# Cross-attention with a gated output: the opening stage reordered

## The chip, the cores and the metric

The kernel runs on one core of a Trainium2 chip. The metric is the device time of one execution in microseconds (us); lower is better. It is measured as the median of several runs.

## The reference

All tensors are float32. There are 16 batches of 112 rows (`x`, width 512) and 375 memory rows each (`ctx`, width 256). Cut to what matters:

```
memory_proj    = memory @ W_mem.T                        # (b, 375, 512)
scores         = hidden @ memory_proj.T / sqrt(512)
attn           = softmax(scores)
memory_context = attn @ memory_proj
gate           = sigmoid([hidden, memory_context] @ W_gate.T + b_gate)
fused          = hidden + gate * memory_context
out            = rmsnorm(fused) * norm_w
```

## The kernel before, in words

The kernel never forms `memory_proj`. It multiplies the queries with the weight first (`q = x W_mem`, 256 wide), takes `scores = q ctx^T`, and attends straight into the 256 wide memory (`a = attn ctx`). The gate's second half then needs the product of the two weights (`ww = W_mem^T W_gate2^T`), formed once, and the context is `a W_mem^T`.

Every float32 product that needs accuracy is made of three matmuls of a faster float type. A tensor is split in a high part (written by ScalarE with `high`, L345) and a low part (`whole - high`, written by VectorE with `low`, L454, or for later parts of `x` by GpSimd with `low_x`, L588). The helper `three` multiplies high by high (L213), low by high (L214) and high by low (L215), always in that order, so its first matmul waits until all parts are there.

The work is staged by hand. Each engine has one instruction stream in fixed order, and semaphores join them.

- Opening: the queries of group 0 (batches 0 to 3) in four depth slices `k`, into two banks (`p_q` and `p_aT`); the product of the weights in four slices `k` (into `p_ctx`); the scores of batches 0 and 1; the first transposes and the first `attend`.
- Loop over batches b = 1 to 15. On TensorE: `score(b + 1)`, `transpose_probs(b)`, the gate's logits from `x` for one tile of 128 output rows (`logits_from_x`, first half), `attend(b)`, the other half, `logits_from_a`, `context`. There are 14 tiles `t` in 15 steps; the step b = 8 has no tile. The queries of the groups 1 to 3 are made by `queries(g, e)`, for the two halves `e`: group 1 at the end of step 1 (e = 0) and within step 2 (e = 1), group 2 likewise in steps 5 and 6, and group 3 in step 8. Both halves go through one bank, `p_q`, so the second waits until VectorE has read the first (`q_ready`).
- VectorE in a step: `gate_context` of the tile before, `neg_row_max(b + 1)`, `read_probsT(b)`, `normalise(b + 1)`, `low_a(b)`, `output`, `low_memory(b + 2)`, `add_bias`. `low_a(b)` is what `logits_from_a` waits for.
- ScalarE in a step: `exponentials(b + 1)`, `square`, `high_memory(b + 2)`, `high_a(b)`, `high_x`, `tanh`. GpSimd: `fuse`, `root`, then the slices `low_x(g, k)` that `LOW_X_AT` puts in the step; the four slices of group 1 stand in step 1.
- SyncE issues nearly all transfers in one order. `load_memT(b)` loads the transposed memory of a batch in one of two raw buffers (`mem_t`); for b = 2 and later it waits until `low_memory(b - 2)` is done, and everything behind it in the queue waits with it. `load_x(1)` loads the raw `x` of group 1.

Of the kernel before, what the change touches and what calls it, by code (L numbers as in the profile page):

```python
# [11 lines left out]
P = 128  # L12
# [10 lines left out]
XN = 4  # L23
SCORE_SCALE = float(D) ** -0.5
# [3 lines left out]
HIGH_X_AT = {1: [(1, 0), (1, 1)], 2: [(2, 0)], 3: [(2, 1)], 5: [(3, 0)], 6: [(3, 1)]}  # L28
# [17 lines left out]
def build(nc: bass.Bass, xT, xN, memT, memN, w_mem, w_memT, w_gateT, vecs, out):  # L46
    with ExitStack() as ctx:
# [27 lines left out]
        mem_t = sb("mem_t", [P, 2, KE * M2])  # L75
# [33 lines left out]
        ld_memT = [sem(f"ld_memT{s}") for s in range(2)]  # L109
# [6 lines left out]
        wq_hi_ok, wq_lo_ok, x0_hi_ok, x0_lo_ok = (sem(n) for n in ("wq_hi_ok", "wq_lo_ok", "x0_hi_ok", "x0_lo_ok"))  # L116
# [94 lines left out]
        def _(pe):  # L211
# [16 lines left out]

            def product_of_weights(k):
                pe.wait_ge(wg2_lo_ok, k + 1)  # L230
                for e in range(KE):
                    mm = three(p_ww[e][:, :], wq_hi[:, k, e * P:(e + 1) * P], wq_lo[:, k, e * P:(e + 1) * P],
                               wg2_hi[:, k], wg2_lo[:, k], k == 0, k == KD - 1)
# [3 lines left out]
            def score(b):  # L237
                g, j = divmod(b, GROUP)
                pe.wait_ge(q_ready, KE * (g + 1))
                pe.wait_ge(memT_ready, b + 1)  # L240
                if b:
                    pe.wait_ge(exp_made, b)
                for e in range(KE):
                    cols = slice(e * M2, (e + 1) * M2)
                    mm = three(p_scores[0:N, 0:M2], q_hi[:, g % 2, e, j * N:(j + 1) * N],
                               q_lo[:, g % 2, e, j * N:(j + 1) * N],
                               mem_t_hi[:, b % 2, cols], mem_t_lo[:, b % 2, cols], e == 0, e == KE - 1)
# [20 lines left out]
            def logits_from_x(t, ks):  # L268
                rows = slice(P * t, P * (t + 1))
                if ks[0] == 0:  # L270
# [3 lines left out]
                    if t >= 2:  # L274
                        pe.wait_ge(biased, t - 1)
                for k in ks:
# [27 lines left out]
            for k in range(KD):  # L304
                pe.wait_ge(wq_lo_ok, k + 1)
                pe.wait_ge(x0_lo_ok, k + 1)
                for e, into in enumerate((p_q, p_aT)):
                    mm = q_part(0, e, k, into)
                    if k == KD - 1:
                        mm.then_inc(q_made, 1)  # L310
# [4 lines left out]
            score(1)  # L315
            pe.wait_ge(ident_ok, 1)
            transpose_probs(0)
            product_of_weights(3)
            attend(0)

            for b in range(1, B):
# [4 lines left out]
                if b in (2, 6):  # L326
                    queries(b // 4 + 1, 1)
                if t is not None:
                    logits_from_x(t, (0, 1))
                else:  # L330
                    queries(3, 0)
                attend(b)
                if t is not None:
                    logits_from_x(t, (2, 3))
                    logits_from_a(t)
                    context(t)
                else:
                    queries(3, 1)
                if b in (1, 5):
                    queries(b // 4 + 1, 0)  # L340

        @block.scalar
        def _(act):
# [3 lines left out]
            def high_memory(b):  # L347
                act.wait_ge(ld_memT[b % 2], 16 * (b // 2 + 1))
# [298 lines left out]
```

## Time and profile before

| what | value |
|---|---|
| median of 3 runs | 167.43 us (166.43 to 167.82) |
| the profiled execution | 166.39 us |
| its span, first to last instruction | 164.6 us |
| TensorE matmul busy | 150.9 us, 92% |
| VectorE busy | 91.3 us, 55% |
| ScalarE busy | 66.6 us, 40% |
| GpSimd busy | 45.2 us, 27% |

The span is what the trace shows; 1.8 us of the profiled execution lie around it. The profiled execution is 1.04 us under the median. Busy matmul time is pipelined time: a matmul's row begins every 0.2 us or so though each lasts 0.4 us, so TensorE's pauses are read from its start times and not from the share.

### The profile page before, as it was taken

The page shows a single profiled execution, that of the slowest core. Times are in us where ns is not written, and L with a number is a line of the kernel's source. Part 1 is how long each engine was busy: PE and PEld are TensorE (multiplying, and loading weights), DVE is VectorE, ACT ScalarE, POOL GpSimd, SP SyncE. Part 2 cuts the span into 40 slices and gives each one's busy share as a digit, 9 for nine tenths or more (in the row PEclk, how much of TensorE's full clock was granted, in tenths as well). Part 3 has the DMA queues.
Part 4 walks back from the last instruction along what each step waited for, and adds up shares of the span by engine and source line. Part 5 has one row for each costly group of instructions (what it writes and reads, how often), then busy time and mean ns, then how long its engine had stood idle before and what let it go on. Part 6 is the DMA issues. An engine that isn't in the chain of part 4 may idle for free.

```text
span 164.6 us, 2271 instructions
## 1 busy us (share of the span) xinstructions
PE 150.9 (92%) x808; PEld 130.9 (80%) x808; DVE 91.3 (55%) x167; ACT 66.6 (40%) x140; POOL 45.2 (27%) x61
## 2 busy tenths in 40 slices
PE   7899989299999999999999999999999999999910
PEld 7687877188888888888888889888888888888800
DVE  0797779116576667516465847455656555534411
ACT  3795496116336433444515161324242424221230
POOL 1000004904234383123317230022222222313131
PEclk9999999999999999999999999999999999999996
DMA  4999999930061556826044541650435240101101
GB/s 161 360 390 317 418 407 390 369 143 0 30 219 72 156 199 208 325 59 232 0 156 161 141 180 70 247 189 0 189 132 201 115 129 4 66 0 64 64 0 64
DMA packets 11098, 27.27 MB, mean 166 GB/s; under 512 B 1232, under 2 KB 2256, under 8 KB 11088
## 3 DMA queue, kind: packets, MB, share of 16 engines
q1 hardware_dynamic: 10800, 26.68, 44.8%
q10 hardware_dynamic: 288, 0.46, 0.8%
q8 instruction: 6, 0.10, 0.3%
q14 instruction: 4, 0.03, 0.1%
HBM read 23.46 MB, written 3.67 MB: 165 GB/s over the span
## 4 chain that ended last, share of the span: by engine, by line
PE 80%; POOL 5%; DVE 5%; ACT 3%; issue 2%; DMA 2%; POOLq 0%; ACTq 0%; DVEq 0%
PE p_aT L263 12%; PE p_logit L213 11%; PE p_logit L215 11%; PE p_logit L214 11%; PE p_ctx L215 4%; PE p_ctx L214 4%; PE p_ctx L213 4%; PE p_q L213 4%; POOL x_lo L588 4%; PE p_scores L213 3%; PE p_scores L214 3%; PE p_scores L215 3%; PE p_q L215 3%; PE p_q L214 3%; PE p_probsT L253 3%
## 5 line engine op out<-in xcount | busy, mean ns | idle before, releaser
L594 POOL TENSOR_TENSOR wg<-wg 128x512 f32<-128x512 f32 x14 | 18.0, 1288 | 70.0 <-DVE wg L506 70.0
L588 POOL TENSOR_TENSOR x_lo<-x_raw,x_hi 128x448 fp32r<-128x448 f32 x12 | 16.2, 1369 | 32.0 <-ACT x_hi L345 32.0
L263 PEld LDWEIGHTS p_aT<-wq,mem_n 128*128 128x128 f32 x192 | 23.9, 191 | 1.2
L390 ACT ACTIVATE wg<-wg 128x512 f32<-128x512 f32 x14 | 8.8, 631 | 38.2 <-DVE wg L501 38.2
L213 PE MATMUL p_logit<-wg_hi,x_hi 128*128 128x512 f32 x56 | 24.2, 433 | 0.0
L263 PE MATMUL p_aT<-wq,mem_n 128*128 128x112 f32 x192 | 23.8, 274 | 0.0
L215 PE MATMUL p_logit<-wg_lo,x_hi 128*128 128x512 f32 x56 | 22.1, 394 | 0.0
L214 PE MATMUL p_logit<-wg_hi,x_lo 128*128 128x512 f32 x56 | 21.9, 391 | 0.0
L363 ACT ACTIVATE probs<-p_scores,neg_max 112x375 f32<-112x375 f32 x16 | 9.2, 575 | 23.0 <-DVE neg_max L480 23.0
L454 DVE TENSOR_TENSOR aT_lo<-p_aT,aT_hi 128x224 fp32r<-128x224 f32 x16 | 6.3, 391 | 21.3 <-ACT aT_hi L345 21.3
L454 DVE TENSOR_TENSOR mem_t_lo<-mem_t,mem_t_hi 128x752 fp32r<-128x752 f32 x16 | 17.8, 1114 | 0.0
L213 PE MATMUL p_q<-x_hi,wq_hi 128*128 128x448 f32 x28 | 10.8, 387 | 4.4 <-POOL x_lo L588 3.2
L506 DVE SCALAR_TENSOR_TENSOR wg<-wg,p_ctx 128x512 f32<-128x512 f32 x14 | 9.6, 687 | 8.9 <-ACT wg L390 8.9
L501 DVE TENSOR_TENSOR wg<-p_logit,bw 128x512 f32<-128x512 f32 x14 | 9.6, 688 | 6.6 <-PE p_logit L215 6.5
L345 ACT ACTIVATE mem_t_hi<-mem_t 128x752 fp32r<-128x752 f32 x16 | 13.1, 817 | 0.0
L474 DVE SCALAR_TENSOR_TENSOR q_lo<-p_q,q_hi 128x448 fp32r<-128x448 f32 x7 | 4.4, 623 | 15.6 <-ACT q_hi L345 15.6
L512 DVE SCALAR_TENSOR_TENSOR wg<-wg,rstd,bw 128x512 f32<-128x512 f32 x14 | 10.9, 779 | 3.2 <-POOL rstd L601 3.1
L215 PEld LDWEIGHTS p_logit<-wg_lo,x_hi 128*128 128x128 f32 x56 | 10.5, 188 | 2.4
L213 PEld LDWEIGHTS p_logit<-wg_hi,x_hi 128*128 128x128 f32 x56 | 10.6, 189 | 1.4 <-DVE wg_lo L454 0.2
L214 PEld LDWEIGHTS p_logit<-wg_hi,x_lo 128*128 128x128 f32 x56 | 10.6, 190 | 1.3
L213 PE MATMUL p_scores<-mem_t_hi,q_hi 128*112 128x376 f32 x32 | 10.8, 337 | 0.8 <-issue 0.7
L480 DVE TENSOR_REDUCE neg_max<-p_scores 112x1 f32<-112x375 f32 x16 | 8.7, 546 | 4.8 <-PE p_scores L215 4.8
(72 smaller groups left out, 296.4 us busy)
## 6 DMA issues: line engine op xcount, KB each, us to landing
mem_n<-memN SPq DMA_DIRECT2D x16, 384.0 KB, 4.2
mem_t<-memT SPq DMA_DIRECT2D x16, 376.0 KB, 3.6
wg<-xN SPq DMA_DIRECT2D x14, 256.0 KB, 2.7
out<-wg SPq DMA_DIRECT2D x14, 256.0 KB, 2.0
x_raw<-xT SPq DMA_DIRECT2D x3, 896.0 KB, 6.4
wg<-w_gateT SPq DMA_DIRECT2D x4, 512.0 KB, 5.9
wq<-w_mem SPq DMA_DIRECT2D x4, 128.0 KB, 4.0
wc<-w_memT SPq DMA_DIRECT2D x1, 512.0 KB, 6.3
```

Of the source, the lines that this page charges most:

```text
L213: pe.matmul(out, w_hi, m_hi, start=first, stop=False)
L214: pe.matmul(out, w_lo, m_hi, start=False, stop=False)
L215: return pe.matmul(out, w_hi, m_lo, start=False, stop=last)
L263: mm = pe.matmul(p_aT[:, e * N:(e + 1) * N], mem_n[:, b % GROUP, t * E + e * P:t * E + (e + 1) * P], probsT[:, b % 2, t * N:(t + 1) * N], ...
L345: nc.scalar.activation(out, whole, ACT.Copy, scale=scale).then_inc(done, 1)
L363: nc.scalar.activation(probs[0:N, b % 2, 0:M], p_scores[0:N, 0:M], ACT.Exp, bias=neg_max[0:N, b % GROUP:b % GROUP + 1], accum_out=row_sum[ ...
L454: nc.vector.tensor_tensor(out, whole, f32(high), ALU.subtract).then_inc(done, 1)
L501: nc.vector.tensor_tensor(gated[:, t % 2], p_logit[t % 2][:, :], bw[:, 0], ALU.add).then_inc(biased, 1)
L506: nc.vector.scalar_tensor_tensor(out=gated[:, t % 2], in0=gated[:, t % 2], scalar=1.0, in1=p_ctx[t % 2][:, :], op0=ALU.add, op1=ALU.mult)\
L512: nc.vector.scalar_tensor_tensor(out=x_nat[:, t % XN], in0=x_nat[:, t % XN], scalar=rstd[:, t:t + 1], in1=bw[:, 1], op0=ALU.mult, op1=ALU. ...
L588: nc.gpsimd.tensor_tensor(x_lo[:, k, cols], x_raw[:, g % 2, k], f32(x_hi[:, k, cols]), ALU.subtract).then_inc(xs_lo_ok, 1)
L594: nc.gpsimd.tensor_tensor(x_nat[:, t % XN], x_nat[:, t % XN], gated[:, t % 2], ALU.add).then_inc(fused, 1)
```

## The change

1. Transfers: `memN(0)` goes ahead of the first half of the gate weight, the second half goes directly behind the first, and the bias and norm vectors (`bw`) go behind `load_x(1)` and `memT(3)`. The raw memory has three buffers in place of two (`RAW = 3`), so the waits for a free one begin at `memT(3)`.
2. TensorE's opening: the first queries go by term (`first_queries`): high by high for both halves, then low by high, then high by low, each behind a wait for its own operand. `product_of_weights` and `score` are split the same way: their low part of the moving operand has a wait of its own, ahead of the last matmuls only. The fourth slice of the weight product stands before the first transposes, and `score(1)` after them.
3. VectorE makes the high part of `x`'s first slice; ScalarE starts with the weight. The order of both engines in the opening is rewritten; `high_x(1, ...)` goes in step 1 directly behind `high_a(1)`.
4. Queries of groups 1 to 3: all in steps 2, 6 and 8 (`QUERIES_OF`), the first half between the first logits and `attend`, the second behind the second half of the logits from `x`. The second half goes into the idle logits bank (`SPARE_LOGIT`), so the wait for the reading of the first half is gone; in its place stand a wait on `biased`, waits for each slice of `x_lo`, and one on `q_ready` ahead of tile 7's logits.
5. VectorE in every step: `low_memory(b + 2)` goes ahead of `low_a(b)` (it stood behind `output`), and `output` goes behind the low parts of the queries.

```diff
-HIGH_X_AT = {1: [(1, 0), (1, 1)], 2: [(2, 0)], 3: [(2, 1)], 5: [(3, 0)], 6: [(3, 1)]}
+QUERIES_OF = {2: 1, 6: 2, 8: 3}
+SPARE_LOGIT = {1: 0, 2: 0, 3: 1}
+HIGH_X_AT = {2: [(2, 0)], 3: [(2, 1)], 5: [(3, 0)], 6: [(3, 1)]}
...
-                if b >= 2:
-                    sp.wait_ge(memT_ready, b - 1)
-                sp.dma_start(mem_t[:, b % 2], memT[b]).then_inc(ld_memT[b % 2], 16)
+                if b >= RAW:
+                    sp.wait_ge(memT_ready, b - RAW + 1)
+                sp.dma_start(mem_t[:, b % RAW], memT[b]).then_inc(ld_memT[b % RAW], 16)
...
             load_memT(1)
+            load_memN(0)
             sp.dma_start(wg[:, 0:2], w_gateT[:, 0:2]).then_inc(ld_wg1[0], 16)
+            sp.dma_start(wg[:, 2:KD], w_gateT[:, 2:KD]).then_inc(ld_wg1[1], 16)
             load_memT(2)
-            load_memN(0)
-            sp.dma_start(wg[:, 2:KD], w_gateT[:, 2:KD]).then_inc(ld_wg1[1], 16)
             load_memN(1)
             sp.dma_start(wc[:, :, :], w_memT).then_inc(ld_wc, 16)
-            sp.dma_start(bw[:, :, :], vecs).then_inc(ld_bw, 16)
             load_x(1)
             load_memT(3)
+            sp.dma_start(bw[:, :, :], vecs).then_inc(ld_bw, 16)
             load_memN(2)
...
+            def first_queries(k):
+                cols = slice(0, NG)
+                into = (p_q, p_aT)
+                pe.wait_ge(wq_hi_ok, k + 1)
+                if k:
+                    pe.wait_ge(x0_hi_ok, k)
+                else:
+                    pe.wait_ge(x00_hi_ok, 1)
+                for e in range(KE):
+                    pe.matmul(into[e][:, 0:NG], wq_hi[:, k, e * P:(e + 1) * P], x_hi[:, k, cols],
+                              start=(k == 0), stop=False)
+                pe.wait_ge(wq_lo_ok, k + 1)
+                for e in range(KE):
+                    pe.matmul(into[e][:, 0:NG], wq_lo[:, k, e * P:(e + 1) * P], x_hi[:, k, cols],
+                              start=False, stop=False)
+                pe.wait_ge(x0_lo_ok, k + 1)
+                for e in range(KE):
+                    mm = pe.matmul(into[e][:, 0:NG], wq_hi[:, k, e * P:(e + 1) * P], x_lo[:, k, cols],
+                                   start=False, stop=(k == KD - 1))
+                    if k == KD - 1:
+                        mm.then_inc(q_made, 1)
...
             def queries(g, e):
-                pe.wait_ge(xs_lo_ok, KD * g)
-                pe.wait_ge(q_ready, KE * g + e)
+                if e == 0:
+                    into = p_q
+                    pe.wait_ge(q_ready, KE * g)
+                else:
+                    into = p_logit[SPARE_LOGIT[g]]
+                    pe.wait_ge(biased, {1: 1, 2: 5, 3: 6}[g])
                 for k in range(KD):
-                    mm = q_part(g, e, k, p_q)
+                    if e == 0:
+                        pe.wait_ge(xs_lo_ok, KD * (g - 1) + k + 1)
+                    mm = q_part(g, e, k, into)
                 mm.then_inc(q_made, 1)
...
+                    if t == 7:
+                        pe.wait_ge(q_ready, KE * G)
...
             product_of_weights(2)
-            score(1)
+            product_of_weights(3)
             pe.wait_ge(ident_ok, 1)
             transpose_probs(0)
-            product_of_weights(3)
+            score(1)
             attend(0)
...
                 transpose_probs(b)
-                if b in (2, 6):
-                    queries(b // 4 + 1, 1)
                 if t is not None:
                     logits_from_x(t, (0, 1))
-                else:
-                    queries(3, 0)
+                if b in QUERIES_OF:
+                    queries(QUERIES_OF[b], 0)
                 attend(b)
                 if t is not None:
                     logits_from_x(t, (2, 3))
+                if b in QUERIES_OF:
+                    queries(QUERIES_OF[b], 1)
+                if t is not None:
                     logits_from_a(t)
                     context(t)
-                else:
-                    queries(3, 1)
-                if b in (1, 5):
-                    queries(b // 4 + 1, 0)
...
+                if b + 1 < B:
+                    normalise(b + 1)
+                if b + 2 < B:
+                    low_memory(b + 2)
+                if b in QUERIES_OF:
+                    low_q(QUERIES_OF[b], 0, p_q)
+                if b > 1:
+                    low_a(b)
+                if b in QUERIES_OF:
+                    low_q(QUERIES_OF[b], 1, p_logit[SPARE_LOGIT[QUERIES_OF[b]]])
                 if before is not None:
                     output(before)
-                if b + 2 < B:
-                    low_memory(b + 2)
                 if t is not None:
                     add_bias(t)
```

## Rows read from the trace of the kernel before

**Rows 1.** The page: busy us, share of the span and count of each engine.

```profile
PE 150.9 (92%) x808; PEld 130.9 (80%) x808; DVE 91.3 (55%) x167; ACT 66.6 (40%) x140; POOL 45.2 (27%) x61
```

**Rows 2.** Waits of TensorE: who waited for whom, us in total, times, longest.

```profile
PE p_q L213 <- POOL x_lo L588: 3.2, 1, 3.2
...
PE p_q L213 <- DVE x_lo L454: 0.7, 1, 0.7
PE p_scores L213 <- issue: 0.7, 1, 0.7
...
PE p_scores L213 <- DVE mem_t_lo L454: 0.2, 1, 0.2
```

**Rows 3.** Timeline at the start of the opening (start us, duration us, engine, what).

```profile
3.81 0.42 ACT L345 ACTIVATE wq_hi<-wq 128x256 fp32r<-128x256 f32 x1 [0.88 <-DMA wq<-w_mem]
...
4.13 0.56 ACT L345 ACTIVATE x_hi<-x_raw 128x448 fp32r<-128x448 f32 x1
...
4.72 0.62 DVE L454 TENSOR_TENSOR x_lo<-x_raw,x_hi 128x448 fp32r<-128x448 f32 x1
...
5.49 0.44 PE L213 MATMUL p_q<-x_hi,wq_hi 128*128 128x448 f32 x1 [0.74 <-DVE x_lo L454]
...
6.63 0.42 ACT L345 ACTIVATE wq_hi<-wq 128x256 fp32r<-128x256 f32 x1 [1.14 <-DMA wq<-w_mem]
...
10.83 0.39 PE L213 MATMUL p_ctx<-x_hi,wq_hi 128*128 128x512 f32 x1
```

**Rows 4.** Timeline, a low memory on VectorE and the next score.

```profile
20.20 0.94 DVE L454 TENSOR_TENSOR mem_t_lo<-mem_t,mem_t_hi 128x752 fp32r<-128x752 f32 x1
...
21.23 0.40 PE L213 MATMUL p_scores<-mem_t_hi,q_hi 128*112 128x376 f32 x1 [0.66 <-issue]
```

**Rows 5.** Two stages of the opening: busy us of each engine, clock, transfers' share, GB/s.

```profile
12.00:14.00 2.00, 2.00 (x11) 1.71 (x10) 1.95 (x4) 1.33 (x3) 0.00 (x0) 1.00 0.77 217
14.00:34.00 20.00, 16.00 (x87) 13.15 (x86) 12.42 (x24) 10.46 (x20) 6.14 (x4) 1.00 1.01 394
```

**Rows 6.** Timeline around the longest pause of TensorE.

```profile
25.80 1.79 ACT L345 ACTIVATE x_hi<-x_raw 128x896 fp32r<-128x896 f32 x2
...
26.90 6.14 POOL L588 TENSOR_TENSOR x_lo<-x_raw,x_hi 128x448 fp32r<-128x448 f32 x4 [25.43 <-ACT x_hi L345]
...
29.54 0.40 PE L215 MATMUL p_ctx<-wc_lo,aT_hi 128*128 128x512 f32 x1
33.10 0.47 PE L213 MATMUL p_q<-x_hi,wq_hi 128*128 128x448 f32 x1 [3.16 <-POOL x_lo L588]
```

**Rows 7.** Timeline, where the low memory meets GpSimd, and where it doesn't.

```profile
43.89 1.18 POOL L588 TENSOR_TENSOR x_lo<-x_raw,x_hi 128x448 fp32r<-128x448 f32 x1 [3.12 <-ACT x_hi L345]
43.97 1.90 DVE L454 TENSOR_TENSOR mem_t_lo<-mem_t,mem_t_hi 128x752 fp32r<-128x752 f32 x1
...
52.57 0.93 DVE L454 TENSOR_TENSOR mem_t_lo<-mem_t,mem_t_hi 128x752 fp32r<-128x752 f32 x1
```

**Rows 8.** Timeline of step 3 up to its logits from the attended memory.

```profile
46.56 0.33 PE L213 MATMUL p_scores<-mem_t_hi,q_hi 128*112 128x376 f32 x1
...
49.96 0.81 ACT L345 ACTIVATE mem_t_hi<-mem_t 128x752 fp32r<-128x752 f32 x1
...
50.94 1.16 POOL L588 TENSOR_TENSOR x_lo<-x_raw,x_hi 128x448 fp32r<-128x448 f32 x1
...
51.20 0.39 DVE L454 TENSOR_TENSOR aT_lo<-p_aT,aT_hi 128x224 fp32r<-128x224 f32 x1 [1.51 <-ACT aT_hi L345]
...
52.01 0.39 PE L213 MATMUL p_logit<-ww_hi,aT_hi 128*128 128x512 f32 x1
```

**Rows 9.** Timeline, second halves of the queries of the groups 1 and 3.

```profile
36.45 0.62 DVE L474 SCALAR_TENSOR_TENSOR q_lo<-p_q,q_hi 128x448 fp32r<-128x448 f32 x1 [7.08 <-ACT q_hi L345]
...
37.22 0.44 PE L213 MATMUL p_q<-x_hi,wq_hi 128*128 128x448 f32 x1
...
98.20 0.44 PE L213 MATMUL p_q<-x_hi,wq_hi 128*128 128x448 f32 x1 [0.24 <-DVE q_lo L474]
```

More of the change, by code:

```diff
@@ L108, in build @@
         ld_wc, ld_bw = sem("ld_wc"), sem("ld_bw")
-        ld_memT = [sem(f"ld_memT{s}") for s in range(2)]
+        ld_memT = [sem(f"ld_memT{s}") for s in range(RAW)]
         ld_memN = [sem(f"ld_memN{s}") for s in range(GROUP)]
@@ L238, in score @@
                 g, j = divmod(b, GROUP)
-                pe.wait_ge(q_ready, KE * (g + 1))
-                pe.wait_ge(memT_ready, b + 1)
+                rows = slice(j * N, (j + 1) * N)
+                pe.wait_ge(memT_hi_ready, b + 1)
                 if b:
@@ L244, in score @@
                     cols = slice(e * M2, (e + 1) * M2)
-                    mm = three(p_scores[0:N, 0:M2], q_hi[:, g % 2, e, j * N:(j + 1) * N],
-                               q_lo[:, g % 2, e, j * N:(j + 1) * N],
-                               mem_t_hi[:, b % 2, cols], mem_t_lo[:, b % 2, cols], e == 0, e == KE - 1)
+                    pe.wait_ge(q_ready, KE * g + e + 1)
+                    pe.matmul(p_scores[0:N, 0:M2], q_hi[:, g % 2, e, rows], mem_t_hi[:, b % 2, cols],
+                              start=(e == 0), stop=False)
+                    pe.matmul(p_scores[0:N, 0:M2], q_lo[:, g % 2, e, rows], mem_t_hi[:, b % 2, cols],
+                              start=False, stop=False)
+                pe.wait_ge(memT_ready, b + 1)
+                for e in range(KE):
+                    cols = slice(e * M2, (e + 1) * M2)
+                    mm = pe.matmul(p_scores[0:N, 0:M2], q_hi[:, g % 2, e, rows], mem_t_lo[:, b % 2, cols],
+                                   start=False, stop=(e == KE - 1))
                 mm.then_inc(scores_made, 1)
@@ L304, in _ @@
             for k in range(KD):
[L305 to L310, printed above, removed]
+                first_queries(k)
             product_of_weights(0)
@@ L421, in _ @@
                 high(ww_hi[:, e], p_ww[e][:, :], ww_hi_ok)
-            high_wg(3)
+            high_a(0)
+            act.wait_ge(ld_wc, 16)
+            high(wc_hi[:, :, :], wc[:, :, :], wc_hi_ok, 0.5)
             for b in range(1, B):
@@ L456, in low_memory @@
             def low_memory(b):
-                low(mem_t_lo[:, b % 2], mem_t[:, b % 2], mem_t_hi[:, b % 2], memT_hi_ready, b + 1, memT_ready)
+                low(mem_t_lo[:, b % 2], mem_t[:, b % RAW], mem_t_hi[:, b % 2], memT_hi_ready, b + 1, memT_ready)
             def low_wg2(k):
@@ L516, in _ @@
             nc.vector.memset(probs[:, :, M:], 0.0).then_inc(padded, 1)
+            dve.wait_ge(ld_x0[0], 16)
+            nc.vector.tensor_copy(x_hi[:, 0, 0:NG], x_raw[:, 0, 0]).then_inc(x00_hi_ok, 1)
             for k in range(KD):
                 low(wq_lo[:, k], wq[:, k], wq_hi[:, k], wq_hi_ok, k + 1, wq_lo_ok)
-                low(x_lo[:, k, 0:NG], x_raw[:, 0, k], x_hi[:, k, 0:NG], x0_hi_ok, k + 1, x0_lo_ok)
+                low(x_lo[:, k, 0:NG], x_raw[:, 0, k], x_hi[:, k, 0:NG],
+                    x0_hi_ok if k else x00_hi_ok, max(k, 1), x0_lo_ok)
             low_wg2(0)
             low_wg2(1)
-            low_memory(0)
             low_q(0, 0, p_q)
             low_q(0, 1, p_aT)
+            low_memory(0)
             low_wg2(2)
+            neg_row_max(0)
             low_wg2(3)
-            neg_row_max(0)
+            normalise(0)
             low_memory(1)
-            normalise(0)
-            neg_row_max(1)
             read_probsT(0)
             low_wg(0)
+            neg_row_max(1)
+            low_memory(2)
             normalise(1)
             low_wg(1)
-            low_memory(2)
+            low_wg(2)
             low_a(0)
-            dve.wait_ge(ld_bw, 16)
+            read_probsT(1)
+            low_wg(3)
             for b in range(1, B):
```

71 lines of the change are left out of this document (33 added, 38 removed).

## The prediction, made before the changed kernel ran

> **What bounds the kernel now.** I read four views, in this order. The page's engine lines come first: TensorE is busy 92% of the span, with no other engine above 55% [rows 1]. The reader is to see that the change can only win what TensorE loses in pauses, since it makes the same 808 matmuls. The view of TensorE's waits comes next. After the warm-up it names few pauses, and one is large: 3.2 us for GpSimd's `x_lo`; the rest is 0.7 before the first query, 0.7 before a score and 0.2 before another [rows 2], and 0.2 before a query [rows 9]. Then the timeline gives places and true sizes, because a matmul's row lasts longer than its pitch (0.20 us for 448 columns, 0.23 for 512, 0.17 for 376). Measured from start to start, less one pitch, the losses are: 0.33 at 16.30; 0.7 before 21.23 [rows 4]; 3.33 between 29.54 and 33.10 [rows 6]; 0.3 before the queries at 37.22, where `q_lo` ends at 37.07, and its repeat in step 6, at 75.11; 0.4 before 98.20 [rows 9]; 0.1 at 26.93. That is 5.5 us. The last view is the table by stage: from 14 to 34 us the transfers run at a full share (394 GB/s), so an opening transfer lands when the bytes ahead of it are through, and from 12 to 14 us the share was only 0.77 [rows 5]. That gap is SyncE waiting in `load_memT(2)`.
>
> **The start, by term.** Nothing of the first transfers is moved, so weight slice 2 still starts on ScalarE at 6.63, when it lands [rows 3]. Before, the first query waits for the whole chain weight high (3.81), x high (4.13 to 4.69), x low (4.72 to 5.34), and starts at 5.49 [rows 3]. Now its first pair needs only the two high parts. VectorE's copy has no row; its bounds are 0.35 and 0.62 us (the longer is the `x_lo` row of the same shape [rows 3]), and I take 0.5, as a copy reads one tensor. From 4.15 it ends near 4.65 and TensorE starts near 4.75. Slices 0 and 1 are 12 matmuls, 2.5 us, with each low part there just in time: about 7.35. Slice 2 has its high parts at 7.5 (6.63 plus 0.42 for the weight, then `x_hi` to 7.51), and 12 more matmuls of 0.205 end at 10.0. Before, the weight product began at 10.83 [rows 3]. Gain 0.8; bounds 0.4 and 1.0.
>
> **Scores and weight product in the opening.** No matmul is added; finer waits cost nothing, as each is met earlier than the old one, and nothing else stands on that queue. The 0.33 at 16.30 came from `low_memory(1)`; with the fourth slice ahead and the wait only before the last pair, it is covered: gain 0.33. The 0.7 before 21.23 came from `low_memory(2)`, which ended at 21.14 [rows 4]. Now it stands before `normalise(1)` and ends near 19.5; what is late next is the exponential of batch 1 (row maximum 0.55, exponential and its accumulator 0.68, after scores that end one step before `attend(0)`, 1.3 us long): 0.35 is left, gain 0.35. `attend(1)` may wait 0.15 for the later `read_probsT(1)`, and the 0.1 at 26.93 goes. Sum of the opening up to `context(0)`: 0.8 + 0.33 + 0.35 - 0.15 + 0.1 = 1.4.
>
> **Transfers and the third buffer.** SyncE no longer stops before `memT(2)`, so the 0.77 stretch fills: at 395 GB/s it gains 0.9 us of transfer. `x` of group 1 also passes `bw` and `memT(3)`'s wait. Counting the bytes ahead of it at 395 GB/s, and 1.1 us from there to landing, it lands near 21.3, where it landed near 23.3. ScalarE reached it at 25.80 [rows 6], so landing was never the limit and the gain here is that ScalarE comes 1.3 us sooner. What is pushed back is `bw` (near 23.5, needed near 27.8) and `memN(1)`, `memN(2)`, `wc` by less than 1 us; all land ahead of need. I cost the transfers at nothing; if a tile came late it would cost what its landing misses, some tenths.
>
> **The queries of group 1.** GpSimd's four slices end at 33.04 [rows 6]. The first took 2.89 us as VectorE held it off, the others 1.1. Starting 1.3 earlier they end by 32. `queries(1, 0)` now stands behind `score(3)`, the transposes and six logits matmuls (2.8 us) and needs only slice 0: it starts near 31 and needs slice 3 near 32.7. The 3.33 are gone in full; what could be late next is a slice, at most 0.3. The second half has a bank of its own: its wait on `biased` was met by `add_bias(0)` near 28.8, well before. The 0.3 at 37.22, its twin at 75.11 and the 0.4 of group 3 [rows 9] go too: 3.33 + 0.3 + 0.3 + 0.4 = 4.3. The new wait before tile 7's logits stands behind a score and three transposes, 1.3 us; the chain it waits for is matmul end 0.2, `q_hi` 0.55, `q_lo` 0.62 and three hand-overs, 1.5: it costs 0.2, and `output(6)`, queued behind it on VectorE, delays the row maximum and `attend(9)` by 0.1.
>
> **VectorE's new order in the steps.** This is the part that speaks against the change. Step 3 before, from its first score at 46.56: high memory ends 4.2 in, `aT_lo` runs 4.64 to 5.03, and TensorE wants it at 5.45 [rows 8]. Now `low_memory` (0.93) stands ahead of it. Where the step before had no queries, the gate of the last tile comes 0.3 sooner (0.27 in, against 0.60), the high memory ends 3.9 in, `low_memory` 4.85 and `aT_lo` 5.25: no stall. Behind the steps with queries (3 and 7) `output` is queued late, `add_bias` with it, and the chain of gate, fuse, square and high memory is 0.6 later: `aT_lo` ends 5.9 in, a stall of 0.45 in each, 0.9 together. Bounds: nothing, if ScalarE is ahead, and 1.5 each as follows.
>
> What the rows show is that VectorE and GpSimd exclude each other in operations with two SBUF inputs: `mem_t_lo` takes 0.93 alone and 1.90 when GpSimd's `x_lo` had begun 0.08 before it [rows 7]. In steps 3, 4 and 7 `x_lo` comes free 4.0 in (it started 4.38 in before [rows 8]) and `low_memory` 3.9 in: VectorE is first by 0.1 us, a narrow call. The Trainium skill (GPSIMD Engine Reference, Key points) says that GpSimd shares its SBUF interfaces with VectorE and contends with VectorE instructions that have two SBUF inputs. By that rule the trace agrees, with 1.90 against 0.93; the page gives no price and does not say who goes first.
>
> **Sum.** Opening 1.4, queries 4.3, less 0.3 at step 9 and 0.9 in steps 3 and 7: 4.5 us. Everything behind step 9 keeps its pitch, and the tail is unchanged. The span would be 164.6 - 4.5 = 160.1, the profiled time 166.39 - 4.5 = 161.9. The profiled execution is 1.04 under the median of 167.43, so the median goes to 162.9. With the spread of the three runs (1.4 us), about 1%, or 1.7 us, is what a measurement of this kernel can tell from no change.
>
> **The rivals.**
> - A: all new stalls stay away (VectorE's slack is larger than I count, the start gains 1.0): gain 5.9, median 161.5. For it: all other engines are under 55% busy. Against it: the chain of step 3 above.
> - B: GpSimd goes first. `low_memory` before `low_a` then waits out an `x_lo`: 1.1 us more in steps 3, 4 and 7, and the 0.45 that step 4 had no need of: 3.3 to 3.8 lost, gain about 1, median 166.5. For it: one of the clashes in the trace went GpSimd's way [rows 7] and my margin is 0.1. Half of it, one or two of the steps, gives a gain of 2.5 to 3.4, median 164.5.
> - C: slower. The same exclusion with the low memory late in each of the steps 2 to 7. From a loss of 6 us on, that is 1 us or more in all six, the sign turns: at 1.5 each, 9 lost against 5.4 won, median 171. Against it: the steps 2 and 6 have 4.9 us more of queries under which the low parts hide, and step 5's `x_lo` waits for `high_x(3, 0)`, late in the step.
> - D: the opening does not get shorter because transfers or the exclusion keep `x_lo` of group 1 back as before (33.04): TensorE would reach the queries at 31 and lose 0.6 to 1.2 in slices. Median 164. For it: full transfers until 34 us [rows 5].
>
> **How the numbers follow.** Forecast 0.50, A 0.15, B in full 0.07 and in half 0.14, C 0.03, D 0.11. The predicted time is the forecast's, 162.9. Its own bounds are 162.0 to 163.8. The range takes in A, D and half of B: 160.8 to 165.3. Faster by over 1% (under 165.8): forecast, A, D, half of B, and little of B: 0.91. Within 1%: most of B, 0.06. Slower: 0.03.
>
> **What would show it.** After: first query at 4.7 to 4.9; first weight product near 10.0; `context(0)` ends near 28.3; no wait of TensorE for `x_lo` above 0.3; first score of step 3 near 41.3 (46.56 before); `mem_t_lo` ahead of `aT_lo` in each step, and stalls before `p_logit` from the attended memory in steps 3 and 7. Wrong it would be if the waits of TensorE named `aT_lo` with more than 1.5 us, or if the mean of `mem_t_lo` rose well above its 1.1 us.

## The result, and the profile after

| what | before | after |
|---|---|---|
| median | 166.93 us (166.28 to 167.82, 4 runs) | 162.16 us (161.46 to 162.57, 4 runs) |
| the profiled execution | 166.39 us | 162.57 us |
| its span | 164.6 us | 160.8 us |

The ratio is 0.971, with a 95% interval of 0.966 to 0.977: faster by 4.8 us, where 4.5 was forecast. A second time, beside more runs of the kernel before, the same kernel took 161.60 us, ratio 0.964 (0.960 to 0.969), a gain of about 6 us. Why the second gain is larger is taken up below, under the start and under the clock behind the pause. All ratios leave out runs more than 1.5% above the fastest of the same kernel, which the medians of the kernel before in the experiments include.

The engine lines of the page of after, and its line of granted clocks, in 40 slices of the span:

```profile
PE 151.9 (95%) x808; PEld 131.8 (82%) x808; DVE 92.2 (57%) x168; ACT 66.2 (41%) x139; POOL 47.9 (30%) x61
...
PEclk9999999999999999999999999999999999999995
```

The waits of TensorE in after (us in total, times, longest):

```profile
PE p_scores L348 <- DVE warm L556: 1.0, 1, 1.0
PE p_logit L218 <- issue: 0.2, 1, 0.2
```

The first is the warm-up's, which the kernel before has too. Every wait of [rows 2] is gone, the 3.2 us for `x_lo` with them, and one of 0.2 has come, before the logits of tile 7, as forecast. The stages show that the transfers lost their gap: before, the share of the DMA engines in 12:14 was 0.77 [rows 5]. After (busy times with counts, the granted clock, the DMA share, GB/s):

```profile
12.00:14.00 2.00, 2.00 (x10) 1.64 (x10) 2.00 (x4) 2.00 (x4) 0.00 (x0) 1.00 1.03 415
14.00:34.00 20.00, 19.94 (x114) 17.69 (x113) 17.00 (x31) 12.23 (x26) 7.18 (x6) 1.00 0.97 382
```

The place of the old pause, in the timeline of after (start, length, operation):

```profile
25.98 5.88 POOL L630 TENSOR_TENSOR x_lo<-x_raw,x_hi 128x448 fp32r<-128x448 f32 x4 [24.51 <-ACT x_hi L383]
...
28.39 0.39 PE L220 MATMUL p_ctx<-wc_lo,aT_hi 128*128 128x512 f32 x1
28.61 0.33 PE L283 MATMUL p_scores<-mem_t_hi,q_hi 128*112 128x376 f32 x1
...
31.33 0.37 PE L218 MATMUL p_q<-x_hi,wq_hi 128*128 128x448 f32 x1
```

`context(0)` is followed by `score(3)` after one pitch, and the queries stand 2.7 us later, without a wait, while GpSimd still makes its last slice (until 31.86). GpSimd's slices began 0.92 us sooner than in [rows 6]; the forecast had 1.3.

The start is not what was forecast, though. In this execution the first query comes at 4.81, in time, and then:

```profile
4.27 0.40 DVE L559 CAST x_hi<-x_raw 128x448 fp32r<-128x448 f32 x1 [3.26 <-DMA x_raw<-xT]
...
4.81 0.71 PE L231 MATMUL p_q<-x_hi,wq_hi 128*128 128x448 f32 x1
5.32 0.57 PE L231 MATMUL p_aT<-x_hi,wq_hi 128*128 128x448 f32 x1
5.69 0.57 PE L235 MATMUL p_q<-x_hi,wq_lo 128*128 128x448 f32 x1
...
7.18 0.37 PE L231 MATMUL p_q<-x_hi,wq_hi 128*128 128x448 f32 x1
7.40 0.36 PE L231 MATMUL p_aT<-x_hi,wq_hi 128*128 128x448 f32 x1
...
10.90 0.40 PE L265 MATMUL p_ctx<-x_hi,wq_hi 128*128 128x512 f32 x1
```

Until 7.18 the matmuls of 448 columns follow each other every 0.37 us, then every 0.205. The first weight product comes at 10.90; it came at 10.83 before [rows 3]. So in this pair of profiles the start brought nothing, and the whole of the 3.8 us between the two spans was won behind 10.9. That moment is a good cut: below, the **rest** of a kernel is its span less the start of its first weight product. Before it is 164.6 - 10.83 = 153.8, after 160.8 - 10.90 = 149.9.

### The profile page after: what moved, and what is told of

Read it like the earlier page. It is cut to its first block, busy times and chain, and to the rows that moved or that the text cites. A ratio compares the mean times of both kernels' runs of the same rounds, so it can differ in the third digit from the quotient of the medians.

```text
span 160.8 us, 2270 instructions
## 1 busy us (share of the span) xinstructions
PE 151.9 (95%) x808; PEld 131.8 (82%) x808; DVE 92.2 (57%) x168; ACT 66.2 (41%) x139; POOL 47.9 (30%) x61
## 3 DMA queue, kind: packets, MB, share of 16 engines
HBM read 23.46 MB, written 3.67 MB: 169 GB/s over the span
## 4 chain that ended last, share of the span: by engine, by line
PE 95%; DVE 1%; POOL 1%; issue 0%; ACT 0%; POOLq 0%; ACTq 0%; DVEq 0%
PE p_logit L218 14%; PE p_logit L220 14%; PE p_logit L219 14%; PE p_aT L307 13%; PE p_ctx L219 4%; PE p_ctx L218 4%; PE p_ctx L220 4%; PE p_scores L283 4%; PE p_scores L285 3%; PE p_scores L290 3%; PE p_probsT L297 3%; PE p_scores L348 2%; PE p_q L218 2%; PE p_q L219 2%; PE p_q L220 2%; PE p_ctx L265 1%
## 5 line engine op out<-in xcount | busy, mean ns | idle before, releaser
L630 POOL TENSOR_TENSOR x_lo<-x_raw,x_hi 128x448 fp32r<-128x448 f32 x12 | 18.9, 1591 | 36.0 <-ACT x_hi L383 36.0
L428 ACT ACTIVATE wg<-wg 128x512 f32<-128x512 f32 x14 | 8.8, 631 | 35.6 <-DVE wg L542 35.6
L493 DVE TENSOR_TENSOR mem_t_lo<-mem_t,mem_t_hi 128x752 fp32r<-128x752 f32 x16 | 15.0, 940 | 10.5 <-ACT mem_t_hi L383 10.4
L553 DVE SCALAR_TENSOR_TENSOR wg<-wg,rstd,bw 128x512 f32<-128x512 f32 x14 | 12.2, 872 | 3.2 <-POOL rstd L643 3.1
L432 ACT ACTIVATE wg<-wg 128x512 f32<-128x512 f32 x14 | 8.8, 631 | 7.3 <-POOL wg L636 7.3
L218 PE MATMUL p_logit<-ww_hi,aT_hi 128*128 128x512 f32 x28 | 11.3, 404 | 0.0
L219 PE MATMUL p_ctx<-wc_hi,aT_lo 128*128 128x512 f32 x28 | 11.1, 396 | 0.0
L218 PE MATMUL p_ctx<-wc_hi,aT_hi 128*128 128x512 f32 x28 | 11.0, 395 | 0.0
L219 PE MATMUL p_logit<-ww_hi,aT_lo 128*128 128x512 f32 x28 | 11.0, 394 | 0.0
```

Of the source, the lines that this page charges most:

```text
L218: pe.matmul(out, w_hi, m_hi, start=first, stop=False)
L219: pe.matmul(out, w_lo, m_hi, start=False, stop=False)
L493: nc.vector.tensor_tensor(out, whole, f32(high), ALU.subtract).then_inc(done, 1)
L553: nc.vector.scalar_tensor_tensor(out=x_nat[:, t % XN], in0=x_nat[:, t % XN], scalar=rstd[:, t:t + 1], in1=bw[:, 1], op0=ALU.mult, op1=ALU. ...
L630: nc.gpsimd.tensor_tensor(x_lo[:, k, cols], x_raw[:, g % 2, k], f32(x_hi[:, k, cols]), ALU.subtract).then_inc(xs_lo_ok, 1)
```

## The experiments

All results, each beside runs of the kernel before on the same chip, in three groups of kernels (before had medians of 168.05, 168.22 and 168.39, with single runs from 166.02 to 170.79). "Slow until" is the start of the first matmul of the opening at full pitch; where the first query already has it, its own start with "at most".

| kernel | median us | lowest us | ratio (95%) | slow until | first product | rest |
|---|---|---|---|---|---|---|
| before, again | 167.88 | | | 9.40 | 12.24 | 153.9 |
| after, again | 161.60 | 161.18 | 0.964 (0.960 to 0.969) | at most 4.55 | 9.54 | 149.9 |
| queries back | 166.31 | 165.25 | 0.992 (0.987 to 0.997) | at most 4.68 | 9.65 | 154.8 |
| queries only | 163.85 | 162.08 | 0.975 (0.968 to 0.981) | at most 5.63 | 10.62 | 149.6 |
| transfers back | 164.95 | 164.57 | 0.984 (0.980 to 0.989) | 6.9 | 10.60 | 153.3 |
| first as three | 163.13 | 162.03 | 0.972 (0.966 to 0.979) | 10.4 | 12.65 | 150.0 |
| low a first | 161.06 | 160.92 | 0.961 (0.957 to 0.964) | 5.9 | 10.18 | 149.2 |
| score as three | 162.68 | 162.22 | 0.969 (0.965 to 0.973) | 6.7 | 10.57 | 150.4 |
| raw memory last | 161.70 | 161.16 | 0.967 (0.962 to 0.972) | 6.1 | 10.17 | 149.9 |
| low a first, raw memory last | 161.15 | 160.87 | 0.964 (0.959 to 0.969) | 6.3 | 10.36 | 149.2 |
| two buffers | 161.49 | 161.02 | 0.965 (0.961 to 0.970) | 6.9 | 10.51 | 149.3 |
| transfers only | 169.75 | 168.71 | 1.014 (1.007 to 1.021) | 9.7 | 12.35 | 156.8 |

### The queries, undone and alone

After with the queries of groups 1 to 3 where they were, in one bank (ScalarE's and VectorE's readings of them too):

```diff
-                if b in QUERIES_OF:
-                    queries(QUERIES_OF[b], 0)
+                if b in (2, 6):
+                    queries(b // 4 + 1, 1)
...
+                if b in (1, 5):
+                    queries(b // 4 + 1, 0)
```

> The changed kernel with the queries of groups 1 to 3 back at their old places, both halves through one bank; everything else stays changed. Theory (most of the gain is the queries' new place): TensorE's wait for x_lo returns, smaller than the old 3.3 us if it reaches the queries at 28.6 and GpSimd ends near 31.9, so 3.2 us, and 0.3 + 0.3 + 0.4 us more before second halves: 4.0 us slower than the changed kernel, about 166.2. Rival (the opening's transfers and finer waits carry the gain): at most 2 us slower than the changed kernel, about 164.

Measured: 166.31 us, 4.7 more than after in the same group; rest 154.8 against 149.9. The waits of TensorE:

```profile
PE p_q L218 <- POOL x_lo L633: 3.1, 1, 3.1
...
PE p_q L218 <- DVE q_lo L512: 0.3, 1, 0.3
```

The first wait is the prediction's 3.33: from start to start, less one pitch, it is 3.22 here. The second stands before group 3's second half (at 97.25); from step to step 0.46 is lost there and 0.29 in group 2's step, where the twin was forecast. That makes 4.0, but 4.9 are missing from the rest, although 0.42 went in step 9 and 0.43 in steps 3 and 7 together. The timeline and the table by stage show what else there is:

```profile
30.56 0.47 PE L218 MATMUL p_q<-x_hi,wq_hi 128*128 128x448 f32 x1 [3.05 <-POOL x_lo L633]
30.87 0.37 PE L219 MATMUL p_q<-x_hi,wq_lo 128*128 128x448 f32 x1
...
32.53 0.57 PE L220 MATMUL p_q<-x_lo,wq_hi 128*128 128x448 f32 x1
32.90 0.57 PE L218 MATMUL p_q<-x_hi,wq_hi 128*128 128x448 f32 x1
```

```profile
32.00:34.00 2.00, 2.00 (x7) 1.73 (x6) 0.00 (x0) 0.00 (x0) 0.00 (x0) 0.50 0.27 104
34.00:36.00 2.00, 2.00 (x11) 1.90 (x10) 1.16 (x3) 0.55 (x1) 0.00 (x0) 0.65 0.00 0
```

1.4 us after the pause the granted clock falls to 0.50, the lower of TensorE's two levels (1.2 GHz). Until 34.02 the queries come every 0.37 us, then the scores every 0.31. Five queries at 0.165 too much and four scores at 0.15 make 1.4 us, and with it the sum comes to within 0.4 of the 4.9. Group 1's own 0.3 for `q_lo` did not come back: under the longer scores `q_lo` was ready in time. Before, TensorE's idle time there was as long, 3.16 us [rows 6] against 3.05, and no such fall came behind it.

The other side: before, with only the queries moved (the converse diff, with `SPARE_LOGIT` and the waits that belong to it).

> The kernel before with nothing changed but the place, bank and waits of the queries of groups 1 to 3. Theory: the pauses of 3.3, 0.3, 0.3 and 0.4 us go and 0.3 at tile 7 comes: 3.7 to 4.0 us faster than before, about 163.1. Slices of x_lo still end at 33.0 and TensorE comes at 32.9, so at most 0.3 us is left there. Rival: the gain needs the earlier x_lo of the new opening, and without it the queries wait again: under 2.5 us faster, 164.5 or more.

Measured: 163.85 us, ratio 0.975. Its waits of TensorE, all but the warm-up's:

```profile
PE p_q L215 <- DVE x_lo L457: 0.8, 1, 0.8
PE p_scores L215 <- issue: 0.7, 1, 0.7
PE p_scores L215 <- DVE mem_t_lo L457: 0.2, 1, 0.2
```

The waits of the opening are those of [rows 2], and both `x_lo` of group 1 and `q_lo` are gone. Its rest is 149.6, 4.2 under before's and 0.3 **under** that of the whole change. So the queries' new place alone gives what the prediction asked of it (4.3), and all else behind the first weight product sums to nothing: 1.24 won in the opening is lost again in the steps (the terms are below). The whole time is another matter. By medians beside the same runs of before, this kernel is 4.2 us faster and the whole change 6.4, so 2.2 more come with the other parts of the change. The profiled execution is the fastest of six; the six lie at 162.08 and 162.24 and at 163.65 to 164.35, and the section on the first queries says what the upper group is.

### The kernels of both, again

After and before without any edit, to see how far two profiles of one kernel differ.

> The changed kernel once more, to measure it beside the others on one chip. All theories: ratio to the kernel before 0.971 (about 162.2 us), as the first comparison had it. It also tests why its first six matmuls ran at a pitch of 0.37 us until 7.18 us: if the order by term causes it, the slow stretch is there again and as long; if it is where the chip happens to raise the pitch, its end moves between runs of one kernel, and with it the start of the weight product (10.90 in the first trace, near 10.0 without the slow stretch).

> The kernel before once more, one look. It is the control for two things. Its steps without queries took 8.18 us each from transpose to transpose in the first trace, where those of the changed kernel took 8.23: if the chip causes that, this run shows 8.23 here; if the new waits on TensorE's queue do, it shows 8.18. And its first query began at the full pitch (0.205 us) at 5.49: if the pitch is raised at a moment that varies from run to run, it may begin at 0.37 here.

Measured: the rests agree to 0.1 us with the first profiles (149.9; 153.9 and 153.8), the starts don't: 9.54 against 10.90, and 12.24 against 10.83. Two things differ. The first is the pitch. After, again:

```profile
4.55 0.44 PE L231 MATMUL p_q<-x_hi,wq_hi 128*128 128x448 f32 x1
4.83 0.37 PE L231 MATMUL p_aT<-x_hi,wq_hi 128*128 128x448 f32 x1
...
9.54 0.40 PE L265 MATMUL p_ctx<-x_hi,wq_hi 128*128 128x512 f32 x1
```

Before, again:

```profile
8.70 0.57 PE L215 MATMUL p_q<-x_lo,wq_hi 128*128 128x448 f32 x1
9.07 0.49 PE L213 MATMUL p_aT<-x_hi,wq_hi 128*128 128x448 f32 x1
9.40 0.37 PE L214 MATMUL p_aT<-x_hi,wq_lo 128*128 128x448 f32 x1
```

The second is when weight slice 2 lands: ScalarE starts on it at 5.93 in after, again, at 6.48 in after and at 6.63 in before, though its transfer stands at the same place in all three.

### The first queries by term

After, with the first queries as a group of three per half behind waits for both low parts:

```diff
+                pe.wait_ge(wq_lo_ok, k + 1)
+                pe.wait_ge(x0_lo_ok, k + 1)
                 for e in range(KE):
-                    pe.matmul(into[e][:, 0:NG], wq_hi[:, k, e * P:(e + 1) * P], x_hi[:, k, cols],
-                              start=(k == 0), stop=False)
...
+                    mm = q_part(0, e, k, into[e])
```

> The changed kernel with the first queries in the old order of three terms for each half, behind waits for both low parts. Theory: the first query starts at 5.3 to 5.5 us in place of 4.6 to 4.8, and the weight product 0.4 to 0.8 later than the 9.54 of the run that had the full pitch from its start: 0.4 to 0.8 us slower, near 162.3. Rival (the start is set by slices 2 and 3, which land at the same time): under 0.2 us.

Measured: 163.13 us, 1.5 more than after in another group and 1.4 more by the ratios (0.972 against 0.964, of 168); rest 150.0, as in after. By the profile all of it lies in the start: the first query waits 0.6 for `x_lo` and comes at 5.44, and in the profiled execution the slow pitch lasts until 10.4. Of all profiles, the five whose first query comes at 5.44 or later have their first product at 10.62, 10.83, 12.24, 12.35 and 12.65 (mean 11.7), the nine that begin by 4.82 at 9.54 to 10.90 (mean 10.3). The single times point the same way. This kernel's six are 162.03, 162.06 and 162.50, and 163.76, 164.16 and 164.35, two groups as in queries only; the profile of queries only (162.08, full pitch from the first query) is from a lower group, this one (164.35, slow until 10.4) from an upper. The ten runs of after, with the early first query, make one group, 161.18 to 162.57. That an early first query also ends the slow pitch sooner is likely by these counts and not shown: no single edit has many profiles.

### The transfers

After, with both the old order of the transfers and two raw buffers:

```diff
-RAW = 3
+RAW = 2
...
-            load_memN(0)
             sp.dma_start(wg[:, 0:2], w_gateT[:, 0:2]).then_inc(ld_wg1[0], 16)
-            sp.dma_start(wg[:, 2:KD], w_gateT[:, 2:KD]).then_inc(ld_wg1[1], 16)
             load_memT(2)
+            load_memN(0)
+            sp.dma_start(wg[:, 2:KD], w_gateT[:, 2:KD]).then_inc(ld_wg1[1], 16)
...
```

> The changed kernel with two raw memory buffers and the transfer order of before; engine orders stay changed. By the prediction's own step (transfers cost nothing either way) the time stays at the changed kernel's 161.6 to 162.2 us. Rival, worked out from the trace of the changed kernel: low_memory(0) now ends at 13.6 us (11.7 before), so SyncE would stand still until then, the second half of the gate weight would land near 19 where ScalarE wants it at 17.1, ahead of the exponential of batch 1: 1 to 2 us slower than the changed kernel, with a new pause of TensorE before score(2).

Measured: 164.95 us, ratio 0.984; rest 153.3, 3.4 more than after. A stage, a row of SyncE, one of ScalarE and the waits of TensorE show the chain:

```profile
12.00:14.00 2.00, 2.00 (x11) 1.75 (x10) 1.87 (x3) 2.00 (x4) 0.00 (x0) 1.00 0.01 2
...
24.00:26.00 2.00, 2.00 (x6) 1.51 (x6) 2.00 (x5) 1.01 (x2) 0.00 (x0) 0.50 0.96 388
```

```profile
14.14 0.43 SPq L187 DMA_DIRECT2D wg<-w_gateT  x1
...
20.42 0.63 ACT L383 ACTIVATE wg_hi<-wg 128x512 fp32r<-128x512 f32 x1 [3.57 <-DMA wg<-w_gateT]
```

```profile
PE p_scores L283 <- ACT mem_t_hi L383: 2.5, 1, 2.5
```

SyncE waits for a free raw buffer until 13.3, the DMA engines stand still in 12:14, and the second half of the gate weight is issued at 14.14 (after: at 6.80). In ScalarE's new order that half stands ahead of `high_memory(2)`, so ScalarE waits 3.57 us for it and TensorE 2.5 us for `score(2)`. Then the clock falls here too, to 0.50 in 24:26.

Which of the two matters, the order or the buffer? After, with `RAW = 2` and the new order:

> The changed kernel with two raw memory buffers but its new transfer order. It splits the 3.3 us that both cost together when undone. Theory: the order carries most, since the gate weight's second half is issued ahead of the wait for a buffer; the memory of batch 2 is then issued at 13.4 and lands near 17.5, when ScalarE wants it at 17.6, so at most 0.5 us is lost, and steps take 8.19 as with two buffers before: the same time as the changed kernel within 0.5 us. Rival (SyncE's stop for the buffer is the cost): 2 us or more slower, with a pause of TensorE before score(2).

Measured: 161.49 us, rest 149.3: no pause, and 0.6 less than after (the times don't show that, ratio 0.965 against 0.964). With the weight's second half ahead of the waiting `load_memT(2)`, nothing of need stands behind that wait. Beside the new order the third buffer brings nothing.

And before, with the new order and three buffers:

> The kernel before with the third raw buffer and the new transfer order, engine orders unchanged. Theory (transfers land ahead of need in the old engine orders): no pause of TensorE goes, the wait for x_lo stays at 3.2 us, and the time is that of before within 1 us, 166.5 to 168.5. Rival (transfers were a part of the gain by themselves): 1.5 us faster or more.

Measured: 169.75 us, ratio 1.014. The wait for `x_lo` stays as it was (3.1 us, until 34.61 behind a start with a slow pitch), and behind it, in the stages:

```profile
34.00:36.00 2.00, 1.39 (x4) 1.26 (x5) 0.00 (x0) 0.00 (x0) 0.56 (x1) 0.50 0.01 5
36.00:38.00 2.00, 2.00 (x7) 1.79 (x6) 0.00 (x0) 0.00 (x0) 0.00 (x0) 0.50 0.00 0
38.00:40.00 2.00, 2.00 (x7) 1.78 (x7) 0.00 (x0) 0.50 (x1) 0.00 (x0) 0.50 0.00 0
```

The clock had fallen within the pause: the granted clock is 1.00 in 33:33.5 and 0.60 in 33.5:34. The rest of 156.8 is 3.0 over before's. At the half rate from 34.61 to 40.3 the queries and scores took 2.6 more than before, of which 0.3 hid the wait for `q_lo`; steps that are longer (below) make most of what is left. Earlier bytes were worth nothing there: ScalarE's order, not the landing, held `x` back, as the prediction said. In the new engine orders, with two buffers, the transfers' order carries 4.0 us of the rest (153.3 against 149.3) and 3.2 of the time by the ratios. Three buffers with the old order were not tried: `load_memT(2)` would not wait there, so the third buffer may do as much in the order's place.

### VectorE's order in the steps

After, from step 2 on with `low_a(b)` and `output` ahead of `low_memory(b + 2)`, as before:

```diff
-                if b + 2 < B:
+                if b == 1:
                     low_memory(b + 2)
...
                 if before is not None:
                     output(before)
+                if b > 1 and b + 2 < B:
+                    low_memory(b + 2)
```

> The changed kernel with VectorE's order of before from step 2 on: low_a, output, then the low memory. Theory (the new order is what makes TensorE wait for aT_lo in steps 3, 7 and 13, by 0.15, 0.14 and 0.18 us): these three pauses go, 0.5 us faster at most, near 161.4; mem_t_lo clashes with x_lo again and its mean goes back from 0.94 to 1.1 us, at no cost. Rival: the low memory then comes too late for a score and TensorE waits there, same or slower. Steps without queries keep 8.23 us if VectorE's order has nothing to do with it.

Measured: 161.06 us, ratio 0.961, the best of all; rest 149.2 against 149.9. What it took away is seen in step 3 of after, again (the groups of [rows 8]):

```profile
44.56 0.94 DVE L493 TENSOR_TENSOR mem_t_lo<-mem_t,mem_t_hi 128x752 fp32r<-128x752 f32 x1 [1.08 <-ACT mem_t_hi L383]
...
44.70 1.82 POOL L630 TENSOR_TENSOR x_lo<-x_raw,x_hi 128x448 fp32r<-128x448 f32 x1
...
45.42 0.38 DVE L493 TENSOR_TENSOR aT_lo<-p_aT,aT_hi 128x224 fp32r<-128x224 f32 x1
...
45.57 0.40 PE L220 MATMUL p_logit<-wg_lo,x_hi 128*128 128x512 f32 x1
45.73 1.34 DVE L553 SCALAR_TENSOR_TENSOR wg<-wg,rstd,bw 128x512 f32<-128x512 f32 x1
...
45.95 0.47 PE L218 MATMUL p_logit<-ww_hi,aT_hi 128*128 128x512 f32 x1
46.26 0.39 PE L219 MATMUL p_logit<-ww_hi,aT_lo 128*128 128x512 f32 x1
```

The logits from the attended memory start 0.38 behind the one before them and 0.31 apart, at a pitch of 0.23: 0.15 and 0.08 lost. Step 7, from first score to first score, takes 8.45 us and step 13 takes 8.47; in low a first both take 8.24. That is 0.23, 0.21 and 0.23, and the rest of low a first is 0.7 shorter. Its first weight product was 0.64 later in the profile, which is why its span is the same 159.4. The medians differ by 0.5 us between groups and the intervals of the ratios overlap. The same edit with the raw memory allocated last (below) repeats it within one group: 161.15 against 161.70, rest 149.2 against 149.9. Who waits for whom changes: `mem_t_lo` comes second twice (1.89 us at 54.87 and at 84.47), which it never does in after, and GpSimd is held off less. The mean of `mem_t_lo` is 1.054 us against 0.940 in after, that of `x_lo` 1.346 against 1.591. The rows of the groups, first of after, then of low a first (busy, mean ns):

```profile
L630 POOL TENSOR_TENSOR x_lo<-x_raw,x_hi 128x448 fp32r<-128x448 f32 x12 | 18.9, 1591 | 36.0 <-ACT x_hi L383 36.0
L493 DVE TENSOR_TENSOR mem_t_lo<-mem_t,mem_t_hi 128x752 fp32r<-128x752 f32 x16 | 15.0, 940 | 10.5 <-ACT mem_t_hi L383 10.4
```

```profile
L493 DVE TENSOR_TENSOR mem_t_lo<-mem_t,mem_t_hi 128x752 fp32r<-128x752 f32 x16 | 16.9, 1054 | 0.0
L632 POOL TENSOR_TENSOR x_lo<-x_raw,x_hi 128x448 fp32r<-128x448 f32 x12 | 16.0, 1346 | 31.7 <-ACT x_hi L383 31.7
```

### A step that became 0.05 us longer

In steps 10 to 12 a step takes 8.19 us before and 8.23 after, from first score to first score. The first suspect was `score`, now split by term. After, with both operands waited for first and `three` in `score`:

```diff
+                pe.wait_ge(q_ready, KE * (g + 1))
+                pe.wait_ge(memT_ready, b + 1)
                 for e in range(KE):
                     cols = slice(e * M2, (e + 1) * M2)
...
+                    mm = three(p_scores[0:N, 0:M2], q_hi[:, g % 2, e, rows], q_lo[:, g % 2, e, rows],
+                               mem_t_hi[:, b % 2, cols], mem_t_lo[:, b % 2, cols], e == 0, e == KE - 1)
```

> The changed kernel with score's six matmuls in the old order behind waits at its head alone. It tests why a step without queries takes 8.23 us (8.19 in both traces of the kernel before and in the one with the queries alone moved). Theory: the split of score, with its extra waits between matmuls, costs 0.04 us a step; here a step takes 8.19, and the time is 0.5 us shorter, near 161.3. Rival: it is VectorE's order; then the steps stay at 8.23 and the time is the same. In the opening, score(1) waits for the low memory of batch 1 (ends at 17.65, wanted at 17.7): nothing there.

Measured: 162.68 us; the steps stay at 8.23, so the suspect is cleared. The split has a use elsewhere: without it TensorE waits 0.3 for `mem_t_lo` in the opening, and the rest is 0.5 longer.

The second suspect was the addresses behind the raw memory, which a third buffer moves. After, and low a first, with the raw memory allocated last:

```diff
-        mem_t = sb("mem_t", [P, RAW, KE * M2])
...
+        mem_t = sb("mem_t", [P, RAW, KE * M2])
```

> The changed kernel with the raw memory (three buffers) allocated behind all other tiles in place of in their middle, so that those behind it keep the addresses of before; no instruction moves. It tests why a step without queries takes 8.23 us with three buffers and 8.19 with two, whatever the orders are. Theory (the shifted addresses of the tiles behind it slow TensorE's reads, as the context matmuls show with 0.395 against 0.391 us): a step takes 8.19 again, 0.5 us faster, near 161.2. Rival (the earlier transfers are what disturbs): steps stay at 8.23.

> The changed kernel with both: VectorE's old order from step 2 on, and the raw memory allocated last. If both theories hold, it is faster than the changed kernel by 0.5 and another 0.5 us, near 160.7, ratio to the kernel before about 0.958, the fastest of all here. If the address theory falls it equals the kernel with VectorE's old order alone (0.961).

Measured: 161.70 and 161.15 us, rests as without the edit, steps at 8.24 in both. This theory fell as well. But two buffers had 8.18 to 8.20. The first scores of steps 12 and 13, of after, again:

```profile
119.54 0.33 PE L283 MATMUL p_scores<-mem_t_hi,q_hi 128*112 128x376 f32 x1
...
127.78 0.33 PE L283 MATMUL p_scores<-mem_t_hi,q_hi 128*112 128x376 f32 x1
```

and of two buffers:

```profile
120.18 0.33 PE L283 MATMUL p_scores<-mem_t_hi,q_hi 128*112 128x376 f32 x1
...
128.36 0.33 PE L283 MATMUL p_scores<-mem_t_hi,q_hi 128*112 128x376 f32 x1
```

8.24 and 8.18. In the nine profiles with three buffers steps 10 to 12 take 8.22 to 8.26 (transfers only, made from before, among them), in the five with two 8.18 to 8.20. So it goes with the third buffer, which costs some 0.5 us over the loop and most of the 0.6 by which two buffers has the shorter rest; by what path stays open.

## Why the prediction was right

Forecast were 162.9 us and a gain of 4.5; measured were 162.16 and 4.8. The sign and the main term were right; several terms were off and cancelled, and that the sum came within 0.3 us is partly luck: the second comparison, of the same two kernels, gave about 6. By its own steps, taken from before and after, again, the two profiles in which the queries run at full pitch from the start:

- **The queries of group 1.** Right. From the last matmul of `context(0)` to the first score of step 3 the profile of before takes 17.02 us and this one 13.35: 3.67 less, forecast 3.63 (3.33 and the 0.3 of `q_lo`). Alone they give a rest 4.2 shorter, forecast 4.3. Not forecast: a pause of this length can bring the granted clock down to 0.50, behind it or within it (queries back, transfers only, and transfers back behind its own pause), for 1.4 to 2.6 us more. In the two profiles of before it didn't. It is likely a part of why single runs of before reach from 166.0 to 170.8 us, while those of after keep to 161.2 to 162.6. By their mean granted clock the runs of before beside the experiments fall in three groups: 0.989 to 0.991 took 166.0 to 168.1 us, 0.973 to 0.983 took 167.1 to 169.7, and 0.964 to 0.965 took 168.2 to 170.8; no run of after is under 0.984. Where the clock fell in the lower two is not shown, as none of them has a profile. The start can make some 1.5 us of the spread within a group: the two profiles of before, both at 0.99, took 166.39 us and, with the slow pitch until 9.40, 167.88. So on some runs the change is worth some 4 us and on others 6 or more, and the prediction has neither cause in its sum.
- **The start, forecast 0.8, bounds 0.4 to 1.0.** The mechanism is right: the copy took 0.40 us (0.35 to 0.62 were the bounds) and the first query came at 4.55 and 4.81. The term was mis-sized, and the size is not one number: 1.29 at full pitch (10.83 to 9.54), of which up to 0.7 is the earlier landing of weight slice 2 (its transfer was not moved), and -0.07 between the first two profiles, where the slow pitch lasted until 7.18. That the pitch varies was the missing item. Queries only less after, again, which leaves out the queries' own gain, is 0.9 by lowest times (162.08 - 161.18) and 2.2 by medians (163.85 - 161.60).
- **Scores and weight product in the opening, forecast 0.6.** It gave 1.24: the end of `context(0)` moved by 2.53, the first product by 1.29. The pauses of before there (0.33, 0.7, 0.1) went whole, which makes 1.13, and neither the 0.35 for the exponential nor the 0.15 of `attend(1)` came.
- **Transfers at nothing.** This step failed. It asked whether what is pushed back lands in time, and not what the new order of ScalarE needs early: the second half of the weight, which waits behind `load_memT(2)` in the old order. Order and third buffer undone together cost 3.4 us of the rest. The sum held because the change does both orders together. Beside the new order the third buffer is worth nothing, as the prediction had it, or slightly less.
- **VectorE's order, forecast 0.9 in steps 3 and 7.** Right in place, half in size: 0.44 (in queries back, where `output` is not queued late, both stalls are gone). `low_memory` ran first by 0.14 us (44.56 against 44.70), so rival B did not come about: in after `mem_t_lo` stayed at 0.94 and GpSimd paid, with 1.82 for an `x_lo` that takes 1.1 alone. One stall was missed, 0.23 in step 13. Step 9 takes 8.67 against 8.17 before; less the 0.05 of every step, 0.45 are lost, forecast 0.3.
- **"Everything behind step 9 keeps its pitch."** False by 0.05 us a step, 0.5 in all.

The sum of this pair: 1.29 + 1.24 + 3.67 = 6.20 at step 3 (46.56 to 40.36), and 6.32 at the second half of group 3's queries (98.20 to 91.88), the 0.7 won there being nearly eaten by the stalls and the longer steps; 5.2 at the end of the span, after 0.50 in step 9, 0.29 in step 13 (its 0.05 included) and 0.3 in the other five steps.

On whoever goes first, the Trainium skill (SBUF — State Buffer, SBUF: two separate sides) says that the port pair that VectorE and GpSimd share is an exclusive lock held for the whole instruction by the one that started first. The traces agree: 0.94 and 1.82 with VectorE 0.14 ahead, 1.90 for `mem_t_lo` with GpSimd 0.08 ahead [rows 7].

## What to carry to other kernels

A queue that stops at a wait holds back everything behind it: when a consumer's order is changed, check which transfer it now needs first and what that one stands behind. A long pause of TensorE may cost more than its length, as the granted clock can fall to 0.50 with it, so moving independent work into it pays first; here one such move made 4 of some 6 us. Judge it by the spread of single runs too, and not by one profile, which may show the best of them. And cut the comparison of two profiles at the end of the start-up: the stretch behind it repeats to 0.1 us, the one ahead of it not to 1.

## What was not expected of the hardware

- At the start matmuls of 448 columns come every 0.37 us until a moment between 4.55 or sooner and 10.4 us, different from run to run of one kernel (4.55 or sooner and 7.18; 5.49 or sooner and 9.40), behind a warm-up in each. The records of the granted clock show 1.00 in stages of the opening where the pitch is that of the lower level (in before, again from 6 to 8 us, every matmul 0.37 behind the last). The Trainium skill (TensorE: Matmul & The Clock Gate, What's actually happening) says that the clock starts at the lower of two levels and that activity releases it: the pitches agree, 0.37 and 0.205, near two to one.
- A pause of 2.5 us (transfers back) and one of 3.05 (queries back) were followed by a granted clock of 0.50, some 1.4 us behind their ends; in one of 3.1 (transfers only) the clock fell before the pause was over. Pauses of 3.16 in both profiles of before brought no fall. What decides is open.
- A third raw buffer made each step 0.05 us longer, in both places where it was allocated (8.22 to 8.26 us against 8.18 to 8.20).
